# A GNN kernel: the second edge sum gets a ring of four blocks, the routing stage four consecutive nodes per partition and its normalisation on ScalarE

## The edit

In the second sum the gathered rows and their indices get a ring of four blocks, the selection matrices and the PSUM bank two copies. TensorE no longer multiplies by the identity; VectorE adds the sum so far while it takes the window out of PSUM, one block behind. A group's statistics are taken after a later turn of four blocks (`LATE` and `RING` set how much later). In the routing a partition holds four consecutive nodes, so that its piece of a table is one run of 4 KB where it was four of 1 KB; each load and store is cut into partitions 0 to 111 and 112 to 124. The normalisation moves from VectorE to ScalarE, and the places of the rows are counted per partition first.

```diff
+RING = 4
+LATE = 2
...
+                steps.then(nc.vector.tensor_scalar(begin[:, :], need[:, 0:G + 1], float(LATE + RING - 1), float(NB), ALU.add, ALU.min))
+                steps.then(nc.vector.tensor_copy(T["late"][:, :], begin[:, :]))
+                steps.then(nc.vector.tensor_scalar(T["late"][:, :], T["late"][:, :], RING.bit_length() - 1, None, ALU.arith_shift_right))
...
-        index = sb("c_index", [128, 2, CH], I32)
-        rows = sb("c_rows", [128, CH, D])
+        index = sb("c_index", [128, RING, CH], I32)
+        rows = sb("c_rows", [128, RING, CH, D])
         at_base = sb("c_at_base", [128, WIN])
-        sel = sb("c_sel", [128, CH, WIN])
+        sel = sb("c_sel", [128, 2, CH, WIN])
...
-        sum_ps = life.enter_context(nc.psum_tensor("c_sum_ps", [128, D], F32))
         o = sb("c_group_sums", [SUB, PER, D])
+        sum_ps = life.enter_context(nc.psum_tensor("c_sum_ps", [128, 2, 512], F32))
...
+        half_in = [[sem(f"c_rows_in{r}_{h}") for h in range(2)] for r in range(RING)]
...
+                return engine.value_load(column_of(T["late"], g), min_val=0, max_val=TURNS)
...
+                    with engine.Fori(first, end) as turn:
+                        for r in range(RING):
+                            body(turn, r)
+            turns(0, late(0))
...
+                turns(late(g - 1), late(g))
+                group_behind(g - 1)
+        def free_since(engine, b, w, windows, q):
+            least = engine.alloc_register()
+            visits = engine.alloc_register()
+            engine.reg_alu(least, engine.to_reg(windows * (b - 1) + w * WIN), engine.to_reg(q), ALU.min)
+            engine.reg_alu(visits, least, 0, ALU.max)
+            return engine.snap(visits, donate=True, min_val=0)
...
+                def add_to_sums(b):
                     with sp.Fori(0, windows) as w:
                         q = sp.snap(q_reg)
                         nodes = M["sum1"][bass.ds(window_row(sp, T, P, b, w), WIN), :]
-                        apart(sp, stored, q * 16, S["started"])
+                        apart(sp, stored, q * 16 + 16, S["started"])
                         sp.dma_start(so_far[:, :], nodes).then_inc(loaded, 16)
-                        apart(sp, win_out, q + 1, S["started"])
+                        apart(sp, win_out, q + 2, S["started"])
                         sp.dma_start(nodes, win[:, :]).then_inc(stored, 16)
                         sp.reg_add(q_reg, q_reg, 1)
-                with sp.Fori(0, P.blocks) as b:
-                    block_windows(b)
-                apart(sp, stored, sp.snap(q_reg) * 16, S["started"])
+                sp.sem_inc(stored, 16)
+                with sp.Fori(0, NB) as b:
+                    add_to_sums(b)
+                apart(sp, stored, sp.snap(q_reg) * 16 + 16, S["started"])
...
+                def gather(turn, r):
+                    b = turn * RING + r
+                    apart(pool, index_set, b + 1, S["started"])
+                    if not isinstance(b, int):
+                        apart(pool, rows_used, windows * (b - (RING - 1)) * CH + CH, S["started"])
+                    for j in range(CH):
+                        nc.gpsimd.indirect_dma_start(out=rows[:, r, j, :], out_offset=None, in_=M["rel"],
+                                                     in_offset=bass.IndirectOffsetOnAxis(ap=index[:, r, j:j + 1], axis=0)).then_inc(half_in[r][j // HALF], 16)
+                for r in range(RING):
+                    gather(0, r)
+                with pool.Fori(1, TURNS) as turn:
+                    for r in range(RING):
+                        gather(turn, r)
...
+                def sum_block(turn, r):
+                    b = turn * RING + r
+                    with pe.Fori(0, windows) as w:
+                        q = pe.snap(q_reg)
+                        pe.wait_ge(win_out, free_since(pe, b, w, windows, q) + 1)
+                        for j in range(CH):
+                            if j % HALF == 0:
+                                pe.wait_ge(half_in[r][j // HALF], turn * (16 * HALF) + 16 * HALF)
+                                pe.wait_ge(sel_done, q * 2 + (j // HALF + 1))
+                            nc.tensor.matmul(sum_ps[:, r % 2, 0:D], sel[:, r % 2, j, :], rows[:, r, j, :], start=j == 0, stop=j == CH - 1).then_inc(rows_used, 1)
+                        pe.reg_add(q_reg, q_reg, 1)
...
-                    apart(act, stored, act.snap(q) * 16, S["started"])
+                with act.Fori(0, G) as g:
+                    need = act.value_load(column_of(T["need"], g), min_val=1, max_val=NB)
+                    apart(act, stored, need * windows * 16 + 16, S["started"])
                     apart(act, t_done, g * KD, S["started"])
                     act.dma_start(o[:, :, :], M["sum1"][bass.ds(g * GRP, GRP), :].rearrange("(j p) d -> p j d", p=SUB)).then_inc(o_in, 16)
...
+                for b in range(RING - 1):
+                    nc.vector.tensor_copy(index[:, b, :], T["src"][:, b * CH:(b + 1) * CH]).then_inc(index_set, 1)
...
+                def take_window(q):
+                    dve.wait_ge(rows_used, q * CH + CH)
+                    dve.wait_ge(loaded, q * 16)
+                    bank = sum_ps[:, bass.ds(dve.snap(bank_reg, min_val=0, max_val=1), 1), 0:D].rearrange("p a d -> p (a d)")
+                    nc.vector.tensor_tensor(win[:, :], bank, so_far[:, :], ALU.add).then_inc(win_out, 1)
+                def pick_window(b, r, w, first):
+                    q = dve.snap(q_reg)
+                    dve.wait_ge(sel_done, q * 2)
+                    nc.vector.tensor_scalar(at_base[:, :], T["iota"][:, :], column_of(T["base"], b), column_of(T["offset"], w), ALU.add, ALU.add).then_inc(base_set, 1)
+                    dve.wait_ge(rows_used, free_since(dve, b, w, windows, q) * CH + CH)
+                    dve.wait_ge(base_set, q + 1)
+                    for j in range(CH):
+                        last = nc.vector.tensor_scalar(sel[:, r % 2, j, :], at_base[:, :], column_of(T["dst"], b * CH + j), column_of(weight, b * CH + j),
+                                                       ALU.is_equal, ALU.mult)
+                        if j % HALF == HALF - 1:
+                            last.then_inc(sel_done, 1)
+                    if not first:
+                        take_window(q)
+                    dve.reg_mov(bank_reg, r % 2)
+                    dve.reg_add(q_reg, q_reg, 1)
...
+                    if r == RING - 1:
+                        take_window(dve.snap(q_reg))
+                    following = dve.alloc_register()
+                    dve.reg_alu(following, dve.to_reg(b + (RING - 1)), NB - 1, ALU.min)
+                    coming = dve.snap(following, donate=True, min_val=0, max_val=NB - 1)
+                    nc.vector.tensor_copy(index[:, (r + RING - 1) % RING, :], column_of(T["src"], coming * CH, CH)).then_inc(index_set, 1)
...
+        ahead = sb("e_ahead", [SUB, PER, E1])
+        carry = sb("e_carry", [SUB, E1])
+        row_count = sb("e_row_count", [SUB, E1])
...
+        PARTS = ((0, 112), (112, SUB))
+        LANDED = 16 * len(PARTS)
...
-            return dram[slice(at, at + GRP) if isinstance(g, int) else bass.ds(at, GRP), :].rearrange("(j p) d -> p j d", p=SUB)
+            return dram[slice(at, at + GRP) if isinstance(g, int) else bass.ds(at, GRP), :].rearrange("(p j) d -> p j d", j=PER)
...
-                    sp.dma_start(half(o, g), group_rows(M["sum1"], g)).then_inc(o_in, 16)
-                    sp.dma_start(half(xl, g), group_rows(M["xl"], g)).then_inc(xl_in, 16)
-                    sp.dma_start(half(x2, g), group_rows(M["x2"], g)).then_inc(x2_in, 16)
+                    for to, table, landed in ((o, "sum1", o_in), (xl, "xl", xl_in), (x2, "x2", x2_in)):
+                        for low, high in PARTS:
+                            sp.dma_start(half(to, g)[low:high], group_rows(M[table], g)[low:high]).then_inc(landed, 16)
                 def store(g):
                     apart(sp, x3_done, g + 1, S["started"])
-                    apart(sp, out_in, g * 16, S["started"])
-                    sp.dma_start(group_rows(out, g), half(x3, g)[:, :, 0:D]).then_inc(out_in, 16)
+                    apart(sp, out_in, g * LANDED, S["started"])
+                    for low, high in PARTS:
+                        sp.dma_start(group_rows(out, g)[low:high], half(x3, g)[low:high, :, 0:D]).then_inc(out_in, 16)
...
-                nc.gpsimd.iota(token[:, :], pattern=[[SUB, PER]], base=1, channel_multiplier=1, allow_small_or_imprecise_dtypes=True)
-                nc.gpsimd.memset(ahead[:, :, :], 0.0)
+                nc.gpsimd.iota(token[:, :], pattern=[[1, PER]], base=1, channel_multiplier=PER, allow_small_or_imprecise_dtypes=True)
+                nc.gpsimd.memset(carry[:, :], 0.0)
...
-                    pe.wait_ge(pick, g * PICKS + 6)
-                    flat = chosen[:, :, :].rearrange("p j e -> p (j e)")
```

(87 more changed lines are left out.)

19 lines of the change are left out of this document (5 added, 14 removed).

## The program it belongs to

```python
def _L1_gnn_ref(x, edge_weight, W_rel, b_rel, W_root, gamma, beta, edge_index, batch):
    src, dst = (edge_index[0], edge_index[1])
    msg = x[src] * edge_weight[:, None]
    agg = jax.ops.segment_sum(msg, dst, num_segments=x.shape[0])
    out = agg @ W_rel.T + b_rel + x @ W_root.T
    mean = out.mean(axis=0)
    var = out.var(axis=0)
    out = (out - mean) * jax.lax.rsqrt(var + EPS) * gamma + beta
    out = jax.nn.relu(out)
    return jax.nn.relu(out + x)

def _L1_ffn_ref(h, gate_w, gate_b, w1, b1, w2, b2):
    # 8 experts, C = ceil(1.25 * T / E) slots each
    logits = x @ gate_w + gate_b
    probs = jax.nn.softmax(logits, axis=-1)
    idx = jnp.argmax(probs, axis=-1)
    prb = jnp.take_along_axis(probs, idx[:, None], axis=1)[:, 0]
    one_hot = jax.nn.one_hot(idx, E, dtype=jnp.float32)
    pos = (jnp.cumsum(one_hot, axis=0) * one_hot).sum(-1).astype(jnp.int32) - 1
    kept = pos < C
    ...  # each kept row goes to slot pos of its expert, through two matrices, and back times prb

x = x + _L1_gnn_ref(_layernorm(x), ...)
x = x + _L1_ffn_ref(_layernorm(x)[None], ...)[0]
```

## The kernel as it stood

| | |
|---|---|
| time, median of 3 | 7195.44 us (7184.2 to 7196.64) |
| the profiled execution: time, span | 7211.06 us, 7209.6 us |
| busy PE, DVE, ACT, POOL, of the span | 75%, 46%, 28%, 58% |
| second sum, 5200 to 5700 us: busy POOL, PE, DVE, of 500 us | 362.61, 325.99, 137.62 us |
| the same stretch: granted TensorE clock, DMA share, rate | 0.82, 0.46, 131 GB/s |
| routing, 6300 to 6400 us: busy POOL, DVE, PE, ACT, of 100 us | 52.40, 51.79, 31.46, 27.89 us |
| the same stretch: granted TensorE clock, DMA share, rate | 0.50, 0.42, 138 GB/s |
| mean of one gather in the first sum; of one copy of 128x256 on ScalarE | 1043 ns; 384 ns |

### Profiler output for the unedited kernel

The page is one execution under the profiler, slowest core; times in us unless marked ns, Lnnn a source line. Parts: engine busy times, 40 slices in busy tenths (PEclk is TensorE's granted clock), DMA queues, the critical chain, the costliest instruction groups (busy, mean ns, idle before and its releaser), DMA issues. The chain is left out here.

```text
span 7209.6 us, 111724 instructions
## 1 busy us (share of the span) xinstructions
PE 5375.1 (75%) x24484; PEld 4053.7 (56%) x24485; DVE 3331.9 (46%) x9222; ACT 2033.2 (28%) x3651; POOL 4158.0 (58%) x4227
## 2 busy tenths in 40 slices
PE   3645889999989999899997666666666665334999
PEld 1223777777777777777775333333443333234998
DVE  4992445455554554545553222222222222545765
ACT  1221334444344443444442000000000000223665
POOL 1115665656656566565642777777777775554554
PEclk7876999999999999999998888788878887556999
DMA  6223443334433344333332444444444443443221
GB/s 238 94 95 86 99 104 100 101 100 101 102 98 100 100 99 105 100 98 101 99 87 74 131 132 131 131 132 132 132 130 132 131 131 111 134 135 115 80 66 38
DMA packets 481468, 793.80 MB, mean 110 GB/s; under 512 B 82165, under 2 KB 356637, under 8 KB 481289
## 3 DMA queue, kind: packets, MB, share of 16 engines
q0 software_dynamic: 212096, 505.03, 27.1%
q1 hardware_dynamic: 243568, 261.56, 11.0%
q10 hardware_dynamic: 25625, 25.60, 1.1%
HBM read 594.17 MB, written 199.97 MB: 110 GB/s over the span
## 5 line engine op out<-in xcount | busy, mean ns | idle before, releaser
L568 POOL DMA_INDIRECT b_rows<-kept_rows,b_index x1664 | 1735.6, 1043 | 1222.8 <-PE b_sum_ps L638 768.0
L568 POOL DMA_INDIRECT c_rows<-rel_rows,c_index x1664 | 1579.8, 949 | 746.0 <-issue 422.7
L638 PE MATMUL c_sum_ps<-c_rows,c_sel 128*128 128x256 f32 x3328 | 1287.8, 519 | 768.9 <-DVE c_sel L689 491.6
L638 PEld LDWEIGHTS c_sum_ps<-c_rows,c_sel 128*128 128x128 f32 x3328 | 717.3, 245 | 1330.8 <-DVE c_sel L689 580.1
L638 PE MATMUL b_sum_ps<-b_rows,b_sel 128*128 128x257 f32 x3328 | 947.9, 431 | 343.4 <-DVE b_sel L685 182.5
L638 PEld LDWEIGHTS b_sum_ps<-b_rows,b_sel 128*128 128x128 f32 x3328 | 671.2, 211 | 583.9 <-DMA b_rows<-kept_rows,b_index 243.4
L1095 ACT ACTIVATE b_h_part<-b_h_ps,b_shift,b_g 128x500 fp32r<-128x500 f32 x800 | 613.9, 767 | 1113.2 <-PE b_h_ps L923 1113.2
L1239 DVE TENSOR_TENSOR b_h_part<-b_h_full,b_h_part 128x500 fp32r<-128x500 f32 x800 | 531.4, 678 | 437.7 <-ACT b_h_full L1095 437.2
L1414 ACT ACTIVATE c_win<-c_sum_ps 128x256 f32<-128x256 f32 x208 | 79.9, 384 | 2117.0 <-PE c_sum_ps L642 2117.0
L955 PE MATMUL b_y_ps<-first_of_Wo,b_h_part 128*128 128x256 f32 x3200 | 653.8, 297 | 21.5 <-DVE b_h_part L1239 17.7
L672 DVE COPY c_index<-src_of_edge x208 | 44.8, 216 | 1305.6 <-PE c_sum_ps L638 1259.1
(11 more groups left out here) (240 smaller groups left out, 8000.3 us busy)
## 6 DMA issues: line engine op xcount, KB each, us to landing
sum<-b_win POOLq DMA_DIRECT2D x208, 128.5 KB
b_rows<-kept_rows,b_index POOLq DMA_INDIRECT x1664, 2.9
c_rows<-rel_rows,c_index POOLq DMA_INDIRECT x1664, 2.8
c_so_far<-sum SPq DMA_DIRECT2D x208, 128.0 KB, 2.2
sum<-c_win SPq DMA_DIRECT2D x208, 128.0 KB
expert_rows<-a_zeros SPq DMA_DIRECT2D x1, 16640.0 KB
f_w<-in_L_ffn_w POOLq DMA_DIRECT2D x16, 1024.0 KB, 8.4
f_rows<-expert_rows SPq DMA_DIRECT2D x49, 260.0 KB, 2.7
```

What stands on the lines that cost most here:

```text
L568: nc.gpsimd.indirect_dma_start(out=rows[:, j, 0:D], out_offset=None, in_=table, in_offset=bass.IndirectOffsetOnAxis(ap=index[:, parity, j: ...
L638: nc.tensor.matmul(bank, sel[:, j, :], rows[:, j, :], start=j == 0, stop=j == CH - 1 and not onto).then_inc(rows_used, 1)
```

## Timing with the edit

Change in run time: -2.2%.

The changed kernel takes 7030.19 us (median, 7015.82 to 7039.27) against 7189.82 us for the kernel before; the ratio is 0.9778, with a 95% interval of 0.9764 to 0.9792. That is 160 us less. In the two profiled executions the stages can be set side by side. Stretches are read from the first start of one line to the first start of the next.

The account below looks back on a forecast made before the run. GpSimd's issuing of gathers was to bound the second sum, the loads and then GpSimd's own work the routing. 7195 - 80 (second sum) - 145 (routing) = 6970 us, between 6915 and 7050 us.

Parts of the forecast that it names:

- The floor of the second sum: Second sum: 1,664 gathers at 0.949 us plus 0.305 us issue need 2,087 us; of 85 us of waits, 80 go.
- The loads as the pace of the old routing: Routing: its loads set the pace, 19.5 us a group with GpSimd idle 8.37 us; 4 KB runs should land sooner.
- The next bound of the routing: Routing: GpSimd's own 11.2 us a group, VectorE's chain about as long; 13 us a group expected, 145 us less.
- The normalisation on ScalarE: Routing: four normalisations at 0.38 us each; in the slower case they add 1.5 us to each group's chain, 38 us.
- The expert layer unchanged: Expert layer behind the routing: stays as it is, no term in the sum.
- The way to a slower kernel: Second sum's gathers take 1,043 ns, 156 us more; routing stays at loads' pace, plus 38 us; 7390 us if pauses stay; slower: 0.05.

## Looking back

### Why the prediction was right or wrong

The measured 7030 us lies within the range of 6915 to 7050, and the direction was right, but the forecast of 6970 was 60 us too low. One term of the sum was mis-sized, the routing's: 145 us forecast, 95 measured. With the measured 83 and 95 us the sum would be 7017; the other 13 are within what the untouched first stages vary from run to run (the second sum's first gather starts between 3875.5 and 3898.7 us in eight traces). The time is in the range because the range was wide, not because the bound of the routing was right.

The main cause of the gain. The kernel became 160 us faster for two reasons. In the second edge sum the gathers no longer stop when a group of nodes is finished and VectorE, busy with its statistics, is late with the next selection matrices: with the changed second sum alone, the routing as before, the kernel took 7116.8 us for 7197.7, 81 us. In the routing the loads land sooner, mostly because each transfer was cut into 112 and 13 partitions: with one DMA of 125 partitions put back (a single run), GpSimd waited 188 us for the sum's loads again and the routing took 473.0 us instead of 396.9, against 491.8 before.

The floor of the second sum: right in size, with the pauses put down to the wrong engine. The step said that 1,664 gathers of 0.949 us and 0.305 us of issue can't be shortened by a ring and that only 85 us of waits can be won, 80 with a loss at the end. Measured: gathers at 0.951 us with 0.305 between them, 2171.8 us down to 2088.6, 83 us. The step read the pauses of up to 5.0 us as GpSimd standing behind TensorE's transposes of a finished group. They do come with a finished group, but the transposes took 1.0 to 1.9 us, and then TensorE itself stood 4.8 to 5.2 us for selection matrices, as VectorE had the group's statistics to take first. Behind the last gather nothing was lost, 34.4 us for 34.7.

The loads as the pace of the old routing: right, with the wrong reason for the cure. The step credited the runs of 4 KB. With those runs, the new counting and the normalisation on ScalarE, but without the cut, a group still took 17.93 us for 18.72. The cut took it to 14.85. How much of the small rest is the runs' and how much the normalisation's was not tried.

The next bound of the routing: wrong, and this is the step that failed. The prediction put GpSimd's own 11.2 us of work and a VectorE chain of about that length side by side as the next bound, rounded it to 13 us a group, and got 145 us; the group takes 14.85 us and the routing gave 95. The two engines are in series for part of each group, and a single buffer is a third bound; both are visible in outline in the old profile.

- Once round GpSimd and VectorE. GpSimd's scaling and shift used to run while VectorE waited for them. Now that they come early they fall together with VectorE's choice of experts, and operations of 0.2 us take 1.3 to 3.3 us because they stand until GpSimd's ends: about 4 us a group. GpSimd in turn can't send until VectorE has worked out the slots. So the four sends, scaling and shift, the rest of VectorE's choice and the start of the next sends follow one another: 6.29 + 4.87 + 2.73 + 1.10 = 14.99 us, and 13 of the 24 groups take 15.0. With a fill of 4.35 us in place of scaling and shift the same sum is 14.59 and the groups take 14.6.
- The buffer of rows on the way to the experts is single. Copy on ScalarE, start of the sends, four scatters of 1.2 to 2.2 us and 7 us until the last has landed and the next copy begins are one after another: 16.0 us with the scaling left out. In the changed kernel this holds the first groups, at 14.2 to 16.6 us. The old trace had the landing of a scatter at a median of 6.2 us, and it cost nothing there because the loads took longer.

Leaving out scaling and shift alone left a group at 15.31 us, two buffers alone brought 13.76 us and 6991 us for the kernel, and both together (the scaling's 4.7 us on GpSimd being gone as well) 10.50 us. VectorE's own chain is therefore no longer than that, GpSimd's work with the scaling is 11.2 us, and neither alone explains 14.85. Open is how much of the 1.1 us that two buffers gave comes from the loops, which were unrolled by two for it.

The normalisation on ScalarE: sized wrong, without effect. It was put at 0.38 us each from a copy of 128x256 out of PSUM and takes 585 ns in the mean, 2.06 us for the four of a group. It lies beside the chains that set the pace.

The expert layer unchanged: right, 612.8 us for 612.6.

The way to a slower kernel, in which gathers slow down from 949 to 1,043 ns beside a busier VectorE: didn't happen, they take 951 ns.

### What to carry to other kernels

When the wait that sets a loop's pace is taken away, the next bound is seldom the busiest engine's work: follow each single buffer once around, from its write through the landing of what reads it to the next write, and take the landing times from the old profile even where they cost nothing there. Follow in the same way two engines that wait for each other, and add what each does while the other stands. An operation that moves earlier meets others than before, so ask what GpSimd reads or writes while VectorE's small operations run. And when one bound's removal alone changes nothing, remove it together with its neighbour before calling it harmless. A kernel meant to show that two operations don't hold each other shows it only where they overlap: look in its timeline whether they do.

### What the runs showed of the hardware that was not expected

- Transfers of 500 KB as 125 partitions of 4 KB, three of them a group, held a group at 17.93 us; as 112 and 13 partitions they let it go at 14.85, and with the other bounds gone at 10.50.
- Beside a GpSimd operation that reads and writes SBUF, VectorE's two-input operation of 125x32 took 2.28 us; beside one that only fills it, 0.19, seen on three instructions in all. Copies of 125x4, 0.17 us alone, took 1.5 us in the mean when they began beside the first and 4.1 beside the second, until GpSimd's operation ended.
- An addition of 125x8 with one input in SBUF and one in PSUM began inside GpSimd's shift in 21 groups of the kernel with two buffers and took 0.16 us; additions of the same size right behind it, with both inputs in SBUF, were held for 2 us.
- VectorE's `e_chosen` began at 6267.14 us, 0.83 us ahead of GpSimd's scaling by the trace, and still ended with it. So did all 14 that began 0.82 to 0.89 us ahead of it, while none of the 24 that began 1.06 to 1.15 us ahead was held. The spans of GpSimd are rough, so its hold may begin before the recorded start. The send that GpSimd was still at is not what held it: others began inside a send and took 0.19 us.
- A scatter of 125 rows of 1,040 bytes landed 6.2 us after its issue in the median before and 5.1 in the changed kernel, a gather of 128 rows of 1 KB 2.8 us.
